# New start ticks for the expert tiles, and one tick less between a tile's copied rows and its later stages

**Profile.** How to read it: one execution, slowest core, us unless ns; L and a number is a source line. 1 busy time by engine, 2 the same in 40 slices (tenths; PEclk the granted TensorE clock), 3 DMA queues, 4 the chain that set the end, 5 groups by cost and what they waited for, 6 DMA issues and landing times.

```text
span 960.0 us, 26145 instructions
## 1 busy us (share of the span) xinstructions
PE 677.2 (71%) x7916; PEld 601.7 (63%) x7916; DVE 667.2 (70%) x3275; ACT 398.3 (41%) x1412; POOL 398.9 (42%) x510
## 2 busy tenths in 40 slices
PE   2243224378796987778697877779698897998860
PEld 2233213367685776767586776668587796898850
DVE  6776569977868786787978588797858786404303
ACT  0370001135262544436163544527255363565540
POOL 7542365431320514632350543344153463474614
PEclk9556556579697888879698888969799797999995
DMA  5550001233151424435162433425254463676843
GB/s 160 158 164 1 9 28 32 69 102 99 46 146 21 141 88 120 124 82 138 45 171 71 136 100 106 119 63 152 71 155 136 118 191 113 163 220 190 214 114 88
DMA packets 116250, 107.09 MB, mean 112 GB/s; under 512 B 15921, under 2 KB 88561, under 8 KB 116114
## 3 DMA queue, kind: packets, MB, share of 16 engines
q1 hardware_dynamic: 99954, 81.94, 31.7%
q0 software_dynamic: 9920, 20.34, 7.3%
q10 hardware_dynamic: 6240, 3.15, 1.2%
HBM read 75.22 MB, written 27.26 MB: 107 GB/s over the span
## 4 chain that ended last, share of the span: by engine, by line
PE 49%; DVE 28%; POOL 8%; issue 7%; ACT 4%; DMA 2%; ACTq 0%; POOLq 0%; SPq 0%; DVEq 0%
PE ps_h L969 15%; PE ps_y L987 11%; PE ps_wide L922 6%; PE ps_y L988 3%; PE ps_wide L937 3%; PE ps_wide L944 3%; DVE prod L1447 2%; POOL h_T L631 2%; PE ps_scan L902 2%; PE ps_x L962 2%; DVE col L1454 2%; ACT wgt L740 2%; DVE h_rows L1206 1%; POOL xs_dram L608 1%; DVE cross L1457 1%
## 5 line engine op out<-in xcount | busy, mean ns | idle before, releaser
L969 PE MATMUL ps_h<-x_T,w_cur 128*128 128x128 f32 x1360 | 202.0, 295 | 6.0 <-ACT x_T L746 2.8
L753 ACT ACTIVATE hid<-ps_h,b_sb 128x128 f32<-128x128 f32 x680 | 194.9, 373 | 8.3 <-issue 6.8
L969 PEld LDWEIGHTS ps_h<-x_T,w_cur 128*128 128x128 f32 x1360 | 177.4, 203 | 32.9 <-ACT x_T L746 16.5
L987 PE MATMUL ps_y<-w_sb,hid 128*128 x1360 | 185.3, 280 | 15.1 <-ACT y_out L761 14.4
L987 PEld LDWEIGHTS ps_y<-w_sb,hid 128*128 128x128 f32 x1360 | 167.6, 194 | 19.6 <-issue 19.5
L595 POOL TENSOR_TENSOR rstd<-mv,eps_t 128x4 f32<-128x4 f32 x32 | 6.5, 202 | 364.2 <-DVE mv L1161 281.1
L608 POOL DMA_INDIRECT xs_dram<-h_rows,slots x128 | 127.2, 993 | 37.7 <-issue 37.7
L740 ACT ACTIVATE wgt<-cross 128x1 f32<-128x1 f32 (+3 forms) x192 | 61.0, 318 | 155.3 <-DVE cross L1459 95.8
L1445 DVE SCALAR_TENSOR_TENSOR prod<-wgt,cross 128x1 f32<-128x1 f32 (+3 forms) x192 | 33.0, 172 | 101.0 <-ACT wgt L740 99.2
L761 ACT ACTIVATE y_out<-ps_y 128x128 f32<-128x128 f32 x170 | 47.5, 280 | 117.1 <-PE ps_y L988 114.0
L631 POOL DMA_INDIRECT yc<-y_dram,y_slots x72 | 71.7, 996 | 50.6 <-DMA out_dram<-yc 29.9
(11 more groups left out here) (221 smaller groups left out, 1291.6 us busy)
## 6 DMA issues: line engine op xcount, KB each, us to landing
w_cur<-in_L_ffn_W_dram SPq DMA_DIRECT2D x170, 256.0 KB
xg<-xs_dram SPq DMA_DIRECT2D x170, 64.0 KB
y_dram<-y_out SPq DMA_DIRECT2D x170, 64.0 KB
x_sb<-in_L_attn_feature_dram SPq DMA_DIRECT2D x64, 64.0 KB
ring_rows<-v_rows SPq DMA_DIRECT2D x44, 64.0 KB
out_dram<-yc SPq DMA_DIRECT2D x36, 64.0 KB
w_sb<-in_L_ffn_W_dram SPq DMA_DIRECT2D x8, 256.0 KB, 3.9
xs_dram<-h_rows,slots POOLq DMA_INDIRECT x128
```

The lines of the kernel that those rows point to most:

```text
L753: m = act.activation(hid[:, i % 2, f, :], ps_h[:, i % 2, 128 * f:128 * (f + 1)], ACT.Relu, bias=b1_sb[:, e, f:f + 1])
L969: m = pe.matmul(ps_h[:, i % 2, 128 * f:128 * (f + 1)], w1_cur[:, i % WRING, 128 * f:128 * (f + 1)], x_T[:, i % 2, :], start=True, stop=True)
L987: pe.matmul(ps_y[:, 0:128], hid[:, i % 2, f, :], w2_sb[:, e, f, :], start=(f == 0), stop=False)
```

**Old kernel.**

| | before |
|---|---|
| median of 3 runs | 958.58 us |
| the profiled execution's own time | 961.82 us |
| its span | 960.0 us |
| TensorE busy | 677.2 us (71%) |
| VectorE busy | 667.2 us (70%) |
| ScalarE busy | 398.3 us (41%) |
| GpSimd busy | 398.9 us (42%) |
| mean granted TensorE clock | 0.811 |
| chain that ended last | TensorE 49%, VectorE 28%, GpSimd 8% |

**Reference program.**

```python
h = layernorm(x) * (1 + ca) + sa
# attention: a sequential scan over a window of 64 values
def step(buf, q_i):                              # 192 steps, t = 64..255
    ki = concat([buf, 0])
    scores = sum(q_i * ki * w2_w) + w2_b
    v_i = sum(ki * softmax(scores))
    return concat([buf[1:], v_i]), v_i
x = x + ga * layernorm(tanh(v) * h + h)          # with gain and bias
# feed-forward: 8 experts, the best 2 of each token
h = layernorm(x) * (1 + cb) + sb
gates = softmax(top2(h @ router_w + router_b))
for e in range(8):                               # W1: 128x512, W2: 512x128
    acc += (relu(h @ W1[e] + b1[e]) @ W2[e] + b2[e]) * gate_e
out = x + gb * acc
```

**Modification.** The table gives, for each run of tiles, the stage, the first tick, now also the last tick, and the number of tiles; the starts are spread evenly from the first tick to the last. Copied rows (OUT) stay one tick after the transpose; the first layer moves into that same tick, and the relu, the second layer and the copy out move one tick closer as well. The last tile now begins in tick 31 of stage 13 (29 before).

```diff
 TILE_TICKS = {
-    0: ((1, 2, 10), (2, 2, 10), (3, 2, 11)),
-    1: ((4, 2, 10), (5, 2, 10), (6, 2, 11)),
-    2: ((7, 2, 10), (8, 2, 10), (9, 2, 11)),
-    3: ((10, 2, 14), (11, 2, 14), (12, 2, 3)),
-    4: ((12, 5, 16), (13, 0, 7)),
-    5: ((13, 7, 23),),
+    0: ((1, 2, 14, 10), (2, 0, 14, 10), (3, 0, 14, 11)),
+    1: ((4, 2, 14, 10), (5, 0, 14, 10), (6, 0, 14, 11)),
+    2: ((7, 2, 14, 10), (8, 0, 14, 10), (9, 0, 14, 11)),
+    3: ((10, 2, 14, 12), (11, 0, 14, 14), (12, 2, 6, 5)),
+    4: ((12, 7, 20, 14), (13, 0, 8, 9)),
+    5: ((13, 9, 31, 23),),
 }
-    _at = [_s * TICKS + _t + _i for _s, _t, _k in _runs for _i in range(_k)]
+    _at = [_s * TICKS + _t + _i * (_z - _t + 1) // _k for _s, _t, _z, _k in _runs for _i in range(_k)]
-OUT, HIDDEN, RELU, OUTPUT, DONE = 1, 2, 3, 4, 5
+OUT, HIDDEN, RELU, OUTPUT, DONE = 1, 1, 2, 3, 4
```

**Effect.** Change in run time: +5.6%.

The changed kernel takes 1013.35 us (1011.7 to 1015.97, 4 runs) against 958.68 us before. The ratio is 1.0565, with a 95% interval of 1.0546 to 1.0584.

The account below looks back on a forecast made before the run. TensorE and VectorE's recurrence were taken to bound the kernel in turns. From 958.6 us, 38 us saved in the scan stages and 28 us lost in the last two gave about 948 us, range 922 to 974.

Parts of the forecast that it names:

- The spread starts: Eleven scan stages: tile work fills stretches where TensorE idled, steps fall from 38.7 to about 35 us, about 38 us saved.
- The closer distances and two more tiles: Last two stages: 51 tiles each wait 0.5 us for the copy, 25 us; with the added tiles, 28 us lost.
- the 3 us net: Last two stages: two tiles moved there add about 4 us, less some 1 us for the shorter drain.
- the same wait: Scan stages: first-layer matmuls wait for their tile's copy, 0.5 to 0.6 us per tile, much of it hidden by value matmuls.
- The forecast's way to slower: Copy behind a step's exponential: scan stages gain under 1 us each, last two stages' 28 us remain, about 975 us; slower 0.26.

**Why the prediction was wrong: the round trip was priced in the last two stages and left at nothing in the scan.**

The change made the kernel slower, 1013.35 us against 958.68 us; 948 us, range 922 to 974, had been predicted.

**The spread starts were expected to save 38 us in the scan stages.** The direction was right and the size too high. With the new starts and the old distances the kernel took 935.27 us against 959.49 us, 24 us less in the median; in the two profiled executions the part between the first and the last scan stage shrank from 598.3 to 568.6 us, 29.7 us. (The profiled execution with the new starts was the fastest of four, 931.26 us, so figures taken from it may be a few us off the typical run's.) That is 3.0 us in each of the ten stage lengths with tiles, where 3.5 us in eleven had been counted; the steps of the eleventh took 40.5 us in both. Most of the gain, 2.2 of the 3.0 us, lies in the steps in which tiles had run back to back, as the forecast had it. Part of it may be the clock, which the forecast left out: the granted clock of that part rose from 0.84 to 0.87, and TensorE was busy 112.0 us at the lower of its two levels (0.5 of full speed, 1.2 GHz) instead of 132.0 us. If that work took half the time at the full level, this is an estimated 10 us at most.

**The closer distances and two more tiles were expected to cost about 28 us in the last two stages.** This held in the main. The first layer now starts 0.70 us after its tile's transpose (0.11 before), the tile period rose from 2.13 to 2.87 us, and those stages took 22.8 us more. The distances are all of it: with the starts alone, which bring the two tiles, the stages took 169.7 us, 170.0 before, so the 3 us net that had been counted for the tiles and the shorter drain weren't there. With TensorE's second layer placed between the transpose and the first layer, the whole part from the last scan stage's steps on was back at 210.7 us (210.5 before, 240.4 with the change).

**In the scan, the same wait was said to be mostly hidden by the 0.57 us of value matmuls, and entered the sum as nothing. This step failed, and it is the main cause of the measured outcome.** The part between the first and last scan stage is 622.3 us with the whole change and 568.6 us with the starts alone: the distances cost 53.7 us there, 5.4 us a stage with tiles. Alone, on the old starts, they cost 51.4 us there and 73.5 us in the kernel's median time (1032.97 us). The steps of the last scan stage, counted at nothing too, took 7.1 us more.

Where only the bare round trip had to be hidden, the forecast was right: on the old starts, tiles transposed in ticks 5, 6, 7 and 10 of a stage had the next first layer 0.77 us behind them with either distances, and came every 2.88 us. What it overlooked lies around these ticks:

- The value matmuls stand in eight of the sixteen step ticks only. Without them ahead of it, the first layer started 0.70 us after the transpose instead of 0.11 (tick 11). With the old starts most stages have only two or three such tiles of ten or eleven, and the scan lost 51.4 us all the same, so this is the smaller part.
- The copy isn't next on ScalarE. In a scan tick it stands behind the exponential (0.3 us), the copy out of an older tile (0.28 us), twice a stage a copy of old values (0.59 us) and once the next queries (0.78 us, itself waiting for TensorE). Behind the queries the first layer came 2.93 us after the transpose instead of 1.73, behind the old values 1.19 us instead of 0.77. With this copy moved up right behind the exponential both waits were back at 1.73 and 0.77 us and the changed kernel took 987.84 us, 25 us less in the median; in the profiled executions it was 28.2 us less, 19.7 of them in the scan part.
- Before, TensorE's first layer needed a copy of ScalarE's preceding tick, so TensorE could run a tick ahead of ScalarE's place. Now it needs one of the same tick, which stands behind that step's exponential, and the next exponentials in turn stand behind the relus. The recurrence felt it: VectorE's wait for the exponential came to 99.2 us before, 72.5 us with the starts alone, 125.4 us with the whole change, and 153.6 us with the distances alone. That the lost tick of lead is behind this is argued from the programs' order; no run tests it by itself.

The clock may hold a share as well. With the new starts the distances brought the granted clock of the scan part from 0.87 down to 0.84, with the old starts from 0.84 to 0.82. TensorE was busy 153.0 us at the lower level with the whole change and 112.0 us with the starts alone. If that work took half the time at the full level, up to an estimated 20 of the 53.7 us went this way, as a consequence of the waits. No run separates it.

**The forecast's way to slower had the copy behind the exponential, but priced this as a lost gain** (under 1 us left of 3.5 us in each stage, 975 us in all), and named nothing else in ScalarE's queue. In fact the distances cost more in the scan than the spread brought: 53.7 us against 29.7 us.

What of the 53.7 us is what: 27.0 us come back when the second layer is put between transpose and first layer (959.2 us, equal to the kernel before), and 19.7 us when the copy goes up on ScalarE's side. These overlap, and with both at once the second layer waited 55.8 us for the copy out instead (1012.44 us), so the shares can't be added. The 26.7 us which the first of these orders leaves stay open: queueing on ScalarE, the lost tick of lead and the clock are candidates, and none is shown.

The Trainium skill, "TensorE: Matmul & The Clock Gate", section "Step-by-step: what each phase is for", says that the drain of a matmul overlaps the fill of the next, and that an isolated one can't hide it. By its section "Single matmul latency", at full clock and 128 columns, a lone bf16 matmul would take an estimated 0.22 us. The trace agrees in kind: with all of this at granted clock 1.00, the matmul behind the float32 transpose starts 0.11 us after it, and a copy that needs its result 0.31 us after it, the wait for the semaphore included.

**What to carry to other kernels.**

Shortening a software pipeline by one slot can turn a dependency on the partner engine's previous slot into one on its current slot; the price is the full round trip per item (0.6 to 0.7 us here) plus what stands ahead on the partner's queue, less the work that stands between on the waiting engine, and it has to be counted in every stage that runs the pipeline. Put independent work between producer and consumer (here the second layer, worth 54 us), and spread the items only at the old distance, which alone gave 2.4%. When two engines' orders are changed at once, follow the loop through both: two moves that each gave time back gave nothing together (19.5 us back in the scan, 16.0 us lost in the last part).

**What the runs showed of the hardware.**

- A round trip TensorE, ScalarE, TensorE through a 128x128 float32 copy took 0.63 us at the shortest, at granted clock 1.00, from the transpose's start to the next matmul's start: 0.31 us to the copy, 0.28 us of copy, and 0.04 us to the matmul.
- The profile shows too little of such a wait: 0.43 us idle for a period that grew by 0.7 us. Over the run "busy" TensorE time rose from 677.2 to 714.0 us with the same instructions and about the same mean granted clock (0.811 and 0.816). Some of that is slower work and not hidden waiting: busy time at the lower level rose from 132.0 to 153.0 us in the scan part.
- Where only the distances differ, TensorE's granted clock in the scan part was lower with more waits: 0.87 with the starts alone and 0.84 with the whole change; 0.84 before and 0.82 with the distances alone. In the last part the same two pairs show no such step: 0.90 and 0.89, then 0.89 and 0.91. That the kernels before and after both show 0.84 in the scan part is two opposite shifts: the starts raised it, the distances lowered it.
